# The off-band score work of a chunk, emitted one chunk earlier and spread through the MLP

### What is the reference?

```python
def fenwick_mask(T):
    ...
        step = 1
        while i - step >= 0:
            m[i, i - step] = True
            step *= 2
    m &= np.tril(np.ones((T, T), dtype=bool))
...
attn = jnp.einsum('bhtd,bhsd->bhts', q, k) * scale
attn = jnp.where(mask[None, None], attn, -jnp.inf)
attn = jax.nn.softmax(attn, axis=-1)
out = jnp.einsum('bhts,bhsd->bhtd', attn, v)
...
s = jnp.einsum('btd,dm->btm', x, Win) + bin_
h = jax.nn.relu(s[..., None] * W1 + b1)
g = jnp.einsum('btmh,mh->btm', h, W2) + b2
out = jnp.einsum('btm,md->btd', g, Wout) + bout
```

### What was edited?

The off-band score code moves into a function that returns a list of steps (two multiplies and one matmul each) and a function that finishes them (exponentials, transposes, copies). Once the next chunk's q, k and v are emitted, its steps are emitted between the MLP's matmuls: one after each of the first three hidden matmuls, two after each of the eight W2 matmuls, the rest and the finish ahead of W_out. Only a chunk without such a cache builds them at its top. The scores now have the fixed banks 5 and 6, and the hidden layer's pool of banks shrinks from six to four (one of them is left out while it holds the W2 sum), with three hidden matmuls ahead in place of five. The multiplies, matmuls, exponentials and transposes are the same.

```diff
+        SPB = (5, 6)
+
+        def build_sparse(c2, qz_done2, qkv_done2):
...
+            sc_banks = [SPB[k] for k in range(nbank)]
...
+                for dc in range(NDC):
+                    def step(vi=vi, oi=oi, o=o, dc=dc, scp=scp, col0=col0, a=a, w=w):
+                        es = ei_cell[0] % 3
...
+                        lo_eng = "gpsimd" if dc % 2 == 0 else "vector"
+                        t_e1 = P.emit(lo_eng, lambda ec, elo=elo, qlo=qlo, kap_lo=kap_lo: ec.tensor_mul(
+                            elo, qlo, kap_lo), deps=dq + ebuf_rd[es] + (scr_rd if es == 1 else []))
+                        t_e2 = P.emit("vector", lambda ec, ehi=ehi, qhi=qhi, kap_hi=kap_hi: ec.tensor_mul(
+                            ehi, qhi, kap_hi), deps=dq + ebuf_rd[es] + (scr_rd if es == 1 else []))
...
+                        t_mm = P.emit("tensor", lambda ec, out_ap=out_ap, boap=boap, e_in=e_in, dc=dc: ec.matmul(
+                            out_ap, boap, e_in, start=(dc == 0), stop=(dc == NDC - 1)),
...
+            def finish():
...
+                    t_exp = P.emit("scalar", lambda ec, in_ap=in_ap, out_ap=out_ap: ec.activation(
+                        out_ap, in_ap, AF.Exp, bias=-8.0, scale=0.125),
...
+            if sparse_cache is None:
+                sp_steps0, sp_fin0, sct_ready = build_sparse(c, qz_done, qkv_done)
+                for s_ in sp_steps0:
+                    s_()
+                if sp_fin0 is not None:
+                    sp_fin0()
+            else:
+                sct_ready = sparse_cache
...
                 qkv_cache = emit_qkv_v(qkv_st)
+                nb3, nc3 = sched[idx + 1]
+                sp_steps, sp_finish, sparse_cache = build_sparse(
+                    nc3, qkv_cache[1], qkv_cache[4])
...
-            HPOOL = (2, 3, 4, 7, 5, 6)
+            HPOOL = (2, 3, 4, 7)
...
-            NHB = 5
+            NHB = 3
             for ic in range(NHB):
                 sTb_rd = [emit_hmm(ic, [])]
+                pop_sp(1)
...
                 hT_rd[hs] = [t_g_last]
+                pop_sp(2)
             t_gT = P.emit("scalar", lambda ec, pbG=pbG: ec.activation(
...
             pbr_set(biG, [t_gT])
+            while sp_steps:
+                sp_steps.pop(0)()
+            if sp_finish is not None:
+                sp_finish()
```

More of the change, by code:

```diff
@@ L558, in emit_ln1_block, with get_war @@
             return t_norm1, emit_ln1_tr(t_norm1)
+        SPB = (5, 6)
+        def build_sparse(c2, qz_done2, qkv_done2):
+            t0s = c2 * CH
+            tile0s = t0s // 128
+            sct_ready2 = {}
+            steps = []
+            valid_big = [(oi, o) for oi, o in enumerate(BIG) if t0s + CH > o]
+            if not valid_big:
+                return steps, None, sct_ready2
+            per_bank = max(512 // CH, 1)
+            nbank = (len(valid_big) + per_bank - 1) // per_bank
+            sc_banks = [SPB[k] for k in range(nbank)]
+            st_cell = {"war": None, "final": None}
+            def get_war():
+                if st_cell["war"] is None:
+                    w = []
+                    for bk in sc_banks:
+                        w += psc_readers[bk]
+                    st_cell["war"] = w
+                return st_cell["war"]
+            ei_cell = [0]
+            for vi, (oi, o) in enumerate(valid_big):
+                scp = rotb[sc_banks[vi // per_bank]]
+                col0 = (vi % per_bank) * CH
+                a = max(0, o - t0s)
+                w = CH - a
+                for dc in range(NDC):
+                    def step(vi=vi, oi=oi, o=o, dc=dc, scp=scp, col0=col0, a=a, w=w):
+                        es = ei_cell[0] % 3
+                        ei_cell[0] += 1
+                        kap_lo = kT[0:64, dc * T + t0s + a - o: dc * T + t0s + a - o + w]
+                        kap_hi = kT[64:128, dc * T + t0s + a - o: dc * T + t0s + a - o + w]
+                        qlo = qZ[0:64, dc * CH + a: dc * CH + a + w]
+                        qhi = qZ[64:128, NDC * CH + dc * CH + a: NDC * CH + dc * CH + a + w]
+                        if es != 1:
+                            e0 = (es // 2) * CH
+                            elo = ebuf[0:64, e0 + a:e0 + a + w]
+                            ehi = ebuf[64:128, e0 + a:e0 + a + w]
+                            e_in = ebuf[:, e0 + a:e0 + a + w]
+                        else:
+                            elo = tmpsp[0:64, VA_W + a: VA_W + a + w]
+                            ehi = tmpsp[64:128, VA_W + a: VA_W + a + w]
+                            e_in = tmpsp[:, VA_W + a: VA_W + a + w]
+                        dq = qz_done2.get(dc, qkv_done2)
+                        lo_eng = "gpsimd" if dc % 2 == 0 else "vector"
[3 more added lines that the diff above has]
+                            ehi, qhi, kap_hi), deps=dq + ebuf_rd[es] + (scr_rd if es == 1 else []))
+                        boap = bo[:, dc * 16:(dc + 1) * 16]
+                        out_ap = scp[0:16, col0 + a: col0 + a + w]
+                        t_mm = P.emit("tensor", lambda ec, out_ap=out_ap, boap=boap, e_in=e_in, dc=dc: ec.matmul(
+                            out_ap, boap, e_in, start=(dc == 0), stop=(dc == NDC - 1)),
+                            deps=([t_e1, t_e2, t_bo] + get_war()) if dc == 0 else [t_e1, t_e2])
+                        ebuf_rd[es] = [t_mm]
+                        st_cell["final"] = t_mm
+                        for jt in range((t0s + a - o) // 128, (t0s + a - o + w + 127) // 128):
+                            kv_rd[jt].append(t_e1)
+                            kv_rd[jt].append(t_e2)
+                        qT_rd.append(t_e1)
+                        qT_rd.append(t_e2)
+                    steps.append(step)
+            def finish():
+                nonlocal scb_rd, sct_rd
+                t_exp_by_oi = {}
+                for vi, (oi, o) in enumerate(valid_big):
+                    scp = rotb[sc_banks[vi // per_bank]]
+                    col0 = (vi % per_bank) * CH
+                    a = max(0, o - t0s)
+                    w = CH - a
+                    in_ap = scp[0:16, col0 + a: col0 + a + w]
+                    out_ap = scb[0:16, oi * CH + a: oi * CH + a + w]
+                    t_exp = P.emit("scalar", lambda ec, in_ap=in_ap, out_ap=out_ap: ec.activation(
+                        out_ap, in_ap, AF.Exp, bias=-8.0, scale=0.125),
+                        deps=[st_cell["final"]] + t_cst + scb_rd)
+                    t_exp_by_oi[oi] = t_exp
+                for bk in sc_banks:
+                    psc_readers[bk] = list(t_exp_by_oi.values())
+                for i in range(TPC):
+                    qg = tile0s + i
+                    for oi, o in valid_big:
+                        if qg * 128 < o:
+                            continue
+                        bank = rot6_next()
+                        dst = rotb[bank]
+                        src_ap = scb[0:16, oi * CH + i * 128: oi * CH + (i + 1) * 128]
+                        out_ap = sct[:, (i * NO + oi) * 16:(i * NO + oi) * 16 + 16]
+                        idap = identf[0:16, 0:16]
+                        t_tr = P.emit("tensor", lambda ec, dst=dst, src_ap=src_ap, idap=idap: ec.transpose(
+                            dst[:, 0:16], src_ap, idap),
+                            deps=[t_exp_by_oi[oi], t_identf] + psc_readers[bank])
+                        scb_rd = [t_tr]
+                        t_ev = P.emit("vector", lambda ec, dst=dst, out_ap=out_ap: ec.tensor_copy(
+                            out_ap, dst[:, 0:16]), deps=[t_tr] + sct_rd)
+                        psc_readers[bank] = [t_ev]
+                        sct_ready2[(i, oi)] = t_ev
+            return steps, finish, sct_ready2
@@ L573, in build_program @@
         qkv_cache = None
+        sparse_cache = None
         xT1_ready = [[]]
@@ L689, in build_program @@
             qkv_evac, qz_done, v_w, vw_tile, qkv_done = qkv_cache
[L691 to L774, removed]
@@ L983, in build_program, with pop_sp @@
                 qkv_cache = emit_qkv_v(qkv_st)
+                nb3, nc3 = sched[idx + 1]
+                sp_steps, sp_finish, sparse_cache = build_sparse(
+                    nc3, qkv_cache[1], qkv_cache[4])
             else:
                 qkv_cache = None
+                sp_steps, sp_finish, sparse_cache = [], None, None
+            def pop_sp(n):
+                for _ in range(n):
+                    if sp_steps:
+                        sp_steps.pop(0)()
             bi = pb_next()
@@ L1012, in emit_hmm @@
                 if bank is None:
-                    bank = HPOOL[hrot[0] % 6]
+                    bank = HPOOL[hrot[0] % 4]
                     hrot[0] += 1
                     if rotb[bank] is pbG:
-                        bank = HPOOL[hrot[0] % 6]
+                        bank = HPOOL[hrot[0] % 4]
                         hrot[0] += 1
```

### Where does the old version spend its time?

The page is one execution under the profiler, slowest core; times in us unless marked ns, Lnnn a source line. Parts: engine busy times, 40 slices in busy tenths (PEclk is TensorE's granted clock), DMA queues, the critical chain, the costliest instruction groups (busy, mean ns, idle before and its releaser), DMA issues.

```text
span 1519.7 us, 21657 instructions; the slowest of 8 cores (1513.8 to 1519.7 us)
## 1 busy us (share of the span) xinstructions
PE 1110.9 (73%) x6656; PEld 618.7 (41%) x6656; DVE 792.0 (52%) x2080; ACT 401.0 (26%) x899; POOL 186.5 (12%) x193
## 2 busy tenths in 40 slices
PE   0098786887867778678787878787786777867875
PEld 0066353453524435245353535244352443523432
DVE  5245445445565465654653535545546555564464
ACT  0133331323223132132323233131323213212221
POOL 1000101102021030210300010100103103021030
PEclk9999897897968879689698979698796887868876
DMA  9700101001010000100101010100001000010000
GB/s 156 133 1 1 56 1 56 1 1 56 1 56 1 27 30 1 56 1 1 56 1 56 2 56 1 56 1 28 29 1 56 1 31 26 1 55 1 7 23 28
DMA packets 13278, 43.79 MB, mean 29 GB/s; under 512 B 2608, under 2 KB 2864, under 8 KB 13168
## 3 DMA queue, kind: packets, MB, share of 16 engines
q1 hardware_dynamic: 9584, 33.65, 6.2%
q0 software_dynamic: 3584, 8.76, 3.7%
HBM read 34.38 MB, written 16.78 MB: 34 GB/s over the span
## 4 chain that ended last, share of the span: by engine, by line
PE 54%; DVE 20%; issue 13%; ACT 7%; another core or an unknown queue 2%; POOL 1%; DVEq 1%; DMA 1%; ACTq 0%; POOLq 0%; SPq 0%
PE p_o L607 7%; PE p_A L943 6%; PE p_o L661 6%; PE p_B L943 4%; PE p_A L607 3%; PE p_o L485 3%; DVE s_ebuf L729 2%; PE p_B L607 2%; ACT s_pmask L883 2%; PE p_sc L870 2%; DVE s_xT L493 2%; PE p_B L661 2%; DVE s_x L1073 2%; PE p_sc L876 2%
## 5 line engine op out<-in xcount | busy, mean ns | idle before, releaser
L727 POOL TENSOR_TENSOR s_ebuf<-s_qZ,s_kT 64x256 bf16<-64x256 bf16 x94 | 62.7, 667 | 596.9 <-DVE s_qZ L618 554.4
L607 PE MATMUL p_o<-s_xT,s_wqkv 128*128 128x256 bf16 x1152 | 133.6, 273 | 0.0
L883 ACT ACTIVATE s_pmask<-p_sc 128x512 bf16<-128x512 f32 (+1 forms) x192 | 104.0, 592 | 60.5 <-PE p_sc L876 60.0
L607 PEld LDWEIGHTS p_o<-s_xT,s_wqkv 128*128 128x128 bf16 x1152 | 112.7, 98 | 13.1
L943 PE MATMUL p_A<-s_wproj,s_oT 128*128 128x512 bf16 x256 | 101.2, 568 | 5.9 <-DVE s_oT L493 5.0
L432 ACT ACTIVATE s_xln<-s_x 128x1024 f32<-128x1024 f32 x32 | 33.5, 1049 | 252.0 <-DVE s_stats L429 252.0
L485 PE MATMUL p_sc<-s_identf,s_xln 128*128 128x128 f32 x126 | 32.4, 311 | 86.2 <-DVE s_stats L538 76.1
L607 PE MATMUL p_A<-s_xT,s_wqkv 128*128 128x256 bf16 x512 | 68.6, 272 | 34.2 <-DVE s_qZ L618 21.0
L485 PE MATMUL p_o<-s_identf,s_xln 128*128 128x128 f32 x379 | 72.3, 309 | 26.8 <-DVE s_xln L921 26.8
L800 PE MATMUL p_o<-s_vaug,s_pmask 128*128 128x66 bf16 x992 | 70.3, 196 | 28.9 <-ACT s_pmask L883 28.0
L661 PE MATMUL p_o<-s_wqkv,s_xT 128*128 128x512 bf16 x384 | 91.2, 381 | 0.0
(11 more groups left out here) (163 smaller groups left out, 1992.9 us busy)
## 6 DMA issues: line engine op xcount, KB each, us to landing
s_x<-x SPq DMA_DIRECT2D x16, 1024.0 KB, 5.6
y<-s_x SPq DMA_DIRECT2D x16, 1024.0 KB, 4.3
s_wqkv<-wqkv POOLq DMA_DIRECT2D x1, 6144.0 KB, 50.4
s_wproj<-wproj POOLq DMA_DIRECT2D x1, 2048.0 KB, 60.5
s_win<-win POOLq DMA_DIRECT2D x1, 128.0 KB, 60.2
s_woutaug<-wout POOLq DMA_DIRECT2D x1, 128.0 KB, 55.5
s_identf<-ident SPq DMA_DIRECT2D x1, 64.0 KB, 2.0
s_mb<-mb01x POOLq DMA_DIRECT2D x1, 64.0 KB, 55.4
```

Of the source, the lines that this page charges most:

```text
L607: t_mm = P.emit("tensor", lambda ec, pb=pb, lhs=lhs, rhs=rhs, dc=dc: ec.matmul(pb[:, 0:CH], lhs, rhs, start=(dc == 0), stop=(dc == NDC - 1 ...
L727: t_e1 = P.emit(lo_eng, lambda ec, elo=elo, qlo=qlo, kap_lo=kap_lo: ec.tensor_mul(elo, qlo, kap_lo), deps=dq + ebuf_rd[es] + (scr_rd if es ...
L883: t_exp = P.emit("scalar", lambda ec, pm=pm, scp=scp, width2=width2: ec.activation(pm, scp[:, 0:width2], AF.Exp, bias=-8.0, scale=0.125), ...
```

### How fast was the old version?

| | |
|---|---|
| median of 2 runs | 1523.05 us (1522.97 to 1523.12) |
| profiled execution | 1521.3 us, span 1519.7 us on its slowest core |
| TensorE matmul busy | 1110.9 us, 73% |
| VectorE busy | 792.0 us, 52% |
| ScalarE busy | 401.0 us, 26% |
| GpSimd busy | 186.5 us, 12% |
| mean granted TensorE clock | 0.829 to 0.834 of full speed over the cores |
| chain that ended last | TensorE 54%, VectorE 20%, issue 13%, ScalarE 7% |

### Faster or slower?

Faster: a run takes 5.3% less time than it did.

The changed kernel takes 1441.84 us (median of 9 runs) beside 1522.73 us of the kernel before on the same chip: a ratio of 0.9465, 95% interval 0.9448 to 0.9482, some 81 us. The forecast was 1458 us with a range of 1435 to 1492. In one of the nine, four cores ran at a granted clock of 0.82 to 0.84 and it took 1466.04 us; the ratios leave such executions out and compare kernels side by side on one chip.

A forecast was written before the change was run, and what follows sets the result against it. VectorE was taken to limit the off-band stretch; filling its idle MLP time saves about 5.0 us in each of fourteen chunks, 70 us, giving 1453 us. Less a few tenths per chunk for queue coupling: 1458 us, range 1435 to 1492.

The forecast's parts named there:

- idle time in the MLP: MLP before the off-band stretch: VectorE's idle time there is what the next band score gains, about 5.0 us a chunk.
- What bounds the stretch: Off-band stretch: VectorE is the limit, busy 15.46 of 17.70 us; 14.71 us of multiplies plus 1.92 of hidden evacuations.
- The end of the chain: After the multiplies: finish keeps its 2.16 us, and W_out with the residual, 3.60 us, now comes behind it.
- Fewer distances: Chunks with two distances or one: work shrinks on both sides alike, and 5 us of gain remain.
- the sum: Whole kernel: fourteen chunks with off-band distances gain 70 us together, giving 1453 us.
- The discount: Hidden evacuations and multiplies coupled by in-order queues: a few tenths of a microsecond per chunk taken off the gain.
- The other side: MLP and off-band queues wait for each other, stretches add, 1.5 us lost per chunk, 1544 us; slower by over 2%: 0.05.

### Why was the prediction right?

**The main cause.** The kernel gained 81 us because VectorE stood idle for about 5 us in the MLP ahead of every chunk with off-band scores, and multiplies that used to come after the MLP now fill that time. Put behind the MLP in one piece, the same multiplies gained 19 us; spread between the MLP's matmuls they gain 81. In a chunk with three distances the spreading alone is worth 4.94 us (mean of eight). Of these, 3.8 us are idle time filled; 1.1 us are VectorE's busy time, mostly because fewer multiplies are lengthened beside GpSimd. The forecast's idle time in the MLP is 6.91 less 1.93, 4.98 us; that it nearly equals the 4.94 is in part chance. The window of the kernel before from the last copy of v to W_out (length, TensorE, weight loads, VectorE, ScalarE, GpSimd, clock, DMA share and GB/s):

```profile
711.05:717.96 6.91, 4.19 (x19) 1.67 (x18) 1.93 (x4) 2.83 (x6) 0.00 (x0) 0.75 0.00 0
```

**What bounds the stretch: right.** The forecast read VectorE as the limit of the off-band work and added up its queue: 14.71 us of multiplies and 1.92 us of hidden evacuations, 16.63 us. The trace after has 16.24 us, with one gap of 0.39. Giving VectorE 24 more multiplies in such a chunk lengthened the time from the start of W_in to that of W_out by 3.11 us and the kernel by some 29 us; they found no more idle room than that gap, and made up for part of their own time because fewer multiplies were then lengthened beside GpSimd.

**The end of the chain: mis-sized.** The forecast took W_out up to the end of the residual, 3.60 us, as the price that comes behind the finish. It is 2.51 us. In the kernel before, the multiplies stood behind the residual in VectorE's queue; now the next thing is a band score on TensorE, which waits for no residual and starts 2.51 us after W_out. The finish took 2.77 us instead of 2.16. For the chunk that was worked out, 5.0 of the forecast, 1.1 more for W_out, 0.6 less for the finish and 0.4 more for a queue that took 16.24 us instead of 16.63 make 5.9 us, and 5.88 were measured; over the eight three-distance chunks the mean is 6.35.

**Fewer distances: wrong.** The forecast let 5 us remain with two distances or one. Measured from W_in to the next band score, the gain is 6.35 us with three distances, 5.42 with two and 3.67 with one. With one, the 12 multiplies of VectorE are over while the MLP's chain still runs, and the hidden evacuations behind them wait for TensorE as before. W_in to W_out, in which the multiplies now stand, takes 11.01 us there; the MLP alone took 7.84. VectorE's timeline in the changed kernel's first such chunk (start, us, instruction, idle before):

```profile
164.56 0.29 DVE L610 TENSOR_TENSOR s_tmpsp<-s_qZ,s_kT 64x256 bf16<-64x256 bf16 x1
164.88 0.48 DVE L1081 TENSOR_SCALAR s_hT<-p_sc,s_b1col 128x256 bf16<-128x256 f32 x1
166.14 0.48 DVE L1081 TENSOR_SCALAR s_hT<-p_o,s_b1col 128x256 bf16<-128x256 f32 x1 [0.77 <-PE p_B L1089]
167.27 0.48 DVE L1081 TENSOR_SCALAR s_hT<-p_A,s_b1col 128x256 bf16<-128x256 f32 x1 [0.65 <-PE p_B L1089]
```

The fourteen chunks together gained 79.8 us, 5.70 each, where the sum had 70. That the total came within 17 us of the forecast is luck in part: the sum had too little for the eight chunks with three distances and too much for the two with one.

**The discount: right in itself, but outweighed.** A few tenths of a microsecond per chunk were taken off for queues that wait for each other. Such a wait is there, the gap of 0.39 us, in which VectorE waits for a score matmul. But the work around it took 15.85 us instead of 16.63: of the ten multiplies that took 0.75 to 0.77 us before, one now takes 0.62 and one 0.46, and each hidden evacuation holds the queue for 0.40 us and not for 0.48. The banks have a price too: with the new banks and the shorter lookahead alone, and the steps at the old place, the kernel took 1538.43 us, a ratio of 1.0089. The place bought that back: with the steps moved in one piece from the chunk's top to a point ahead of W_out it took 1506.07 us.

**The other side** was that the queues would make the MLP and the off-band stretch simply add, for 1544 us. They do not: W_in to W_out of a three-distance chunk is 19.40 us, where the kernel with the steps in one piece behind the MLP needs 24.34.

**Not the clock.** TensorE's matmul time is 1110.8 us after and 1110.9 before, though the mean granted clock is 0.85 after and 0.83 before.

### What carries over to other kernels?

Look for a stretch that is a chain of small steps between two engines, next to one that a third engine fills, and add up the third engine's idle time in the first: here 5 us a chunk by that sum; the spreading brought 4.94 with three distances, of which 3.8 were idle time. The work must also last as long as the chain: with one distance it ran out, and the whole change brought 3.67 us there. Moving the work earlier is not enough; it has to be emitted between the steps of the chain, since each engine works in order. When work changes its place, ask of each queue what it now waits for: the next band score no longer waited for the residual, and that gave another microsecond.

### What did the runs show of the hardware?

A VectorE multiply of 64 x 256 takes 0.29 us, and up to 0.77 us while GpSimd multiplies. From the changed kernel, GpSimd's timeline and then VectorE's:

```profile
688.28 0.79 POOL L608 TENSOR_TENSOR s_ebuf<-s_qZ,s_kT 64x256 bf16<-64x256 bf16 x1 [1.01 <-PE p_o L614]
689.60 0.66 POOL L608 TENSOR_TENSOR s_tmpsp<-s_qZ,s_kT 64x256 bf16<-64x256 bf16 x1 [0.53 <-PE p_o L614]
688.25 0.29 DVE L610 TENSOR_TENSOR s_tmpsp<-s_qZ,s_kT 64x256 bf16<-64x256 bf16 x1
688.47 0.76 DVE L610 TENSOR_TENSOR s_ebuf<-s_qZ,s_kT 64x256 bf16<-64x256 bf16 x1
689.65 0.75 DVE L608 TENSOR_TENSOR s_ebuf<-s_qZ,s_kT 64x256 bf16<-64x256 bf16 x1
```

A hidden evacuation, which reads PSUM, stays at 0.48 us when GpSimd multiplies through the whole of it:

```profile
1013.92 0.78 POOL L608 TENSOR_TENSOR s_ebuf<-s_qZ,s_kT 64x256 bf16<-64x256 bf16 x1 [1.24 <-PE p_o L614]
1014.20 0.48 DVE L1081 TENSOR_SCALAR s_hT<-p_o,s_b1col 128x256 bf16<-128x256 f32 x1
```

With all off-band multiplies on VectorE, every upper multiply took 0.289 to 0.290 us. So GpSimd's 12 multiplies of a three-distance chunk save VectorE next to nothing: 48 on VectorE alone fill 16.34 us, 36 beside GpSimd 16.24, and W_in to W_out takes 19.72 and 19.40 us on average. The larger multiplies of the weighted sum show the same: on VectorE one of 128 x 1056 takes 1.25 us, but in the kernel before the twelve that ran beside GpSimd's took 2.32 to 2.78, as here:

```profile
738.07 1.95 POOL L829 TENSOR_TENSOR s_tmpsp<-s_vaug,s_sct 128x1056 bf16<-128x1056 bf16 x1 [3.08 <-DVE s_sct L771]
738.81 2.33 DVE L835 TENSOR_TENSOR s_tmpsp<-s_vaug,s_sct 128x1056 bf16<-128x1056 bf16 x1
```

The Trainium skill ("GPSIMD Engine Reference", 1. Specifications) says that GpSimd shares its SBUF interfaces with VectorE and contends with instructions of two SBUF inputs; the trace agrees, with 0.76 against 0.29 us.

Two short multiplies on the upper half of the partitions start 0.20 to 0.21 us apart; where the half changes, the distance is 0.28 to 0.32: starts at 694.68, 694.89 and 695.09 us where the upper half follows itself (upper multiplies done twice), at 688.31, 688.59, 688.91 and 689.21 where the halves alternate (all of them on VectorE). Two on the lower half never follow each other here. A forecast of 1420 us for the kernel with all off-band multiplies on VectorE had taken 0.26 us a start; it took 1451.3. The Trainium skill ("VectorE: DVE Perf Modes", Two Vector instructions with no wait between them) says that an instruction whose operands start in another group of 32 partitions is held until the earlier ones have finished; the rows agree, with starts apart by about the 0.29 us that one takes.
